# A selective-scan mixer: TensorE forms the drive term of four of its sixteen states, and GpSimd takes more of the output products

**Trace summary.** One profiled execution on the slowest core, in us unless ns is written; L12 is line 12 of the kernel. 1 busy time (PEld: TensorE's weight loads), 2 busy tenths in 40 slices (PEclk: granted clock), 3 DMA queues, 4 the chain that ended last, 5 costly groups with the idle time before them and its releaser, 6 DMA issues. The chain is left out here.

```text
span 3995.3 us, 46643 instructions
## 1 busy us (share of the span) xinstructions
PE 3294.7 (82%) x12666; PEld 2070.6 (52%) x12666; DVE 3593.4 (90%) x3917; ACT 2429.6 (61%) x4147; POOL 2658.3 (67%) x2119
## 2 busy tenths in 40 slices
PE   5878878787878778787878888788768999788998
PEld 2444444445444444444444444445436777456776
DVE  4999999999999999999999999999957888786786
ACT  4766575676667566655756575676535564575653
POOL 3898988989798888888898988989921110253110
PEclk7878878796878878687878878797779999898999
DMA  3020211202020211202020211202030113452112
GB/s 139 9 101 21 97 61 50 93 17 94 17 100 17 101 51 59 94 17 93 17 101 17 101 43 67 93 17 85 16 103 17 51 62 117 168 189 79 49 49 80
DMA packets 81582, 275.28 MB, mean 69 GB/s; under 512 B 15212, under 2 KB 24044, under 8 KB 64900
## 3 DMA queue, kind: packets, MB, share of 16 engines
q1 hardware_dynamic: 80516, 270.82, 18.5%
q10 hardware_dynamic: 768, 1.05, 0.1%
HBM read 229.90 MB, written 41.95 MB: 68 GB/s over the span
## 5 line engine op out<-in xcount | busy, mean ns | idle before, releaser
L644 POOL TENSOR_TENSOR slot<-dtu,b_rep 128x512 f32<-128x512 f32 x1536 | 1908.3, 1274 | 125.2 <-PE ysum L350 125.0
L350 PE MATMUL ysum<-ident,slot 128*128 128x128 f32 x6144 | 1091.1, 327 | 468.9 <-DVE slot L735 258.3
L535 ACT ACTIVATE state<-dt,aneg 128x512 f32<-128x512 f32 x1536 | 1046.1, 689 | 538.3 <-DVE slot L735 503.0
L350 PEld LDWEIGHTS ysum<-ident,slot 128*128 128x128 f32 x6144 | 854.9, 168 | 930.4 <-DVE slot L735 429.0
L735 DVE TENSOR_TENSOR slot<-state,c_rep 128x512 f32<-128x512 f32 x1248 | 839.0, 673 | 0.0
L727 DVE TENSOR_TENSOR_SCAN state<-state,carry,slot 128x512 f32<-128x512 f32 x624 | 792.3, 1280 | 3.6 <-ACT state L535 3.4
L727 DVE TENSOR_TENSOR_SCAN state<-state,slot 128x512 f32<-128x512 f32 x624 | 755.8, 1221 | 37.8 <-ACT state L535 37.8
L654 POOL TENSOR_TENSOR slot<-slot,c_rep 128x512 f32<-128x512 f32 x288 | 366.1, 1271 | 246.0 <-ACT carry L544 158.0
L544 ACT ACTIVATE carry<-state 128x1 f32<-128x1 f32 x624 | 103.1, 165 | 315.7 <-DVE slot L735 314.9
L1282 ACT ACTIVATE hid<-ph_l,bias_l 128x512 f32<-128x512 f32 x240 | 165.0, 691 | 207.5 <-PE ph_l L1080 206.2
L1080 PE MATMUL ph_l<-xh,w 128*128 128x512 f32 x720 | 216.5, 410 | 31.6 <-DVE xl L1506 11.3
(11 more groups left out here) (214 smaller groups left out, 4975.6 us busy)
## 6 DMA issues: line engine op xcount, KB each, us to landing
b_rep<-rows_of_b_and_c SPq DMA_DIRECT2D x64, 1024.0 KB, 4.7
c_rep<-rows_of_b_and_c SPq DMA_DIRECT2D x64, 1024.0 KB, 4.6
xres_l<-between_layers SPq DMA_DIRECT2D x18, 1536.0 KB, 10.1
xn_l<-between_layers SPq DMA_DIRECT2D x17, 1536.0 KB, 8.5
between_layers<-y SPq DMA_DIRECT2D x10, 1536.0 KB, 6.3
xn<-in_x SPq DMA_DIRECT2D x16, 768.0 KB, 4.4
xres<-in_x SPq DMA_DIRECT2D x16, 768.0 KB, 4.5
between_layers<-xres SPq DMA_DIRECT2D x16, 768.0 KB, 3.5
```

Source lines behind the costliest of these rows:

```text
L350: last = mm(ysum[:, cols], slot[:, (NS * k + n) % SLOTS, cols], ident[:], start=n == 0 and j == 0, stop=n == NS - 1, is_transpose=True, sk ...
L535: af(state[:, (NS * k + n) % BANKS], dt[:, k], ACT.Exp, scale=aneg[:, k, n:n + 1]).then_inc(exp_done, 1)
L644: tt(slot[:, q % SLOTS], dtu[:, k % 2], b_rep[:, n], ALU.mult).then_inc(dbu_done, 1)
```

**Old kernel.**

| what | value |
|---|---|
| time, median of 3 (range) | 3997.6 us (3991.24 to 4003.83) |
| the profiled execution | 3997.12 us, its span 3995.3 us |
| busy: VectorE / TensorE / GpSimd / ScalarE | 3593.4 / 3294.7 / 2658.3 / 2429.6 us |
| GpSimd, drives (1536 times 1274 ns) | 1908.3 us |
| GpSimd, products with C (288 times 1271 ns) | 366.1 us |
| VectorE, products with C (1248 times 673 ns) | 839.0 us |
| TensorE, sums of the states (6144 transposes) | 1091.1 us |
| VectorE idle ahead of its scans, 1000 to 2800 us | 32.4 us |

**Reference program.**

```python
dt = softplus(dt @ dt_proj_w.T + dt_proj_b)
def step(h, inp):
    dt_t, B_t, C_t, u_t = inp
    dA = jnp.exp(dt_t[..., None] * A)
    h = dA * h + (dt_t * u_t)[..., None] * B_t[:, None, :]
    y = jnp.einsum('bdn,bn->bd', h, C_t)
    return (h, y)
y = jnp.swapaxes(ys, 0, 1) + u * D
y = y * silu(z)
return y @ out_proj_w.T
```

**Patch.** Four of the 16 states (3, 7, 11 and 15) get their drive from TensorE. TensorE turns dt*u (four transposes for each tile of channels) and, once a chunk, the rows of B; ScalarE copies both to SBUF and forms 16 diagonal 128 x 128 matrices of B a chunk; a drive is then four fp32 matmuls of 128 columns, turned dt*u as weights against a diagonal, written to the step's PSUM bank four steps ahead of the scan. ScalarE's decay of these states goes to the SBUF slot instead. GpSimd makes 12 drives in 16 steps instead of 16, and multiplies six states with C instead of three; VectorE multiplies ten instead of 13. TensorE's sums of the states are reordered by `SUM_AT`, so that a state that GpSimd multiplies is summed some steps later. The places of the side work are moved, and waits follow the new uses of the banks.

```diff
@@ -26,24 +26,30 @@
 BX, BY, BZ = 0, 1, 2
 XROWS, XBC = 64, 32
 GROUP = 4
-POOL_N, POOL_LAG = (0, 2, 12), 7
-
-COPY_Y, TURN_Y_AT, GATED_Y_AT = 4, (26, 34, 50, 67, 89, 0), (33, 40, 55, 71, 95, 5)
+POOL_N, POOL_LAG = (0, 2, 6, 7, 9, 10), 7
+PE_N = (3, 7, 11, 15)
+SUM_AT = (3, 2, 5, 7, 9, 11, 10, 13, 9, 15, 15, 11, 12, 13, 15, 15)
+
+COPY_Y, TURN_Y_AT, GATED_Y_AT = 3, (25, 37, 49, 67, 80, 0), (32, 38, 57, 71, 88, 5)
 Y_IN = (BX, BZ, BY, BX, BX, BZ)
-OUT_IN, RES_AT = (BX, BY, BX), (11, 13, 18)
+OUT_AT, OUT_PER = (0, 1, 9), (2, 1, 2)
+OUT_IN, RES_AT = (BX, BY, BX), (7, 10, 17)
 LAST_OUT_AT, LAST_OUT_IN = 89, (BX, BY, BZ)
-MEAN_AT, CENTER_AT, SQUARE_AT, VAR_AT, RSTD_AT, SCALE_AT = 13, 18, 26, 20, 29, 29
-GATE_AT, GATE_IN = (17, 21, 32, 48, 64, 65), (BX, BZ, BY, BX, BY, BZ)
-IN_AT, IN_IN = (27, 29, 31, 39, 42, 43), (BY, BZ, BX, BX, BY, BZ)
-CONV_IN_AT, CONV_AT = (35, 38, 39, 44, 50, 51), (34, 35, 37, 44, 49, 50)
-SILU_AT = (30, 41, 54, 75)
+MEAN_AT, CENTER_AT, SQUARE_AT, VAR_AT, RSTD_AT, SCALE_AT = 13, 17, 25, 23, 30, 29
+GATE_AT, GATE_IN = (17, 20, 33, 50, 64, 71), (BX, BZ, BY, BX, BY, BZ)
+IN_AT, IN_IN = (29, 31, 32, 38, 41, 46), (BY, BZ, BX, BX, BY, BZ)
+CONV_IN_AT, CONV_AT = (36, 37, 39, 43, 47, 54), (35, 36, 37, 45, 47, 51)
+SILU_AT = (29, 41, 55, 78)
 SILU_CONV, SILU_GATE = ((), (0, 1, 2), (3, 4, 5), ()), ((0, 1), (2,), (3,), (4, 5))
-XP_AT, XP_COPY_AT = 48, 60
-DT_AT, DT_IN = (55, 60, 62, 63, 5, 11), (BX, BY, BZ, BX, BZ, BZ)
-DT_READ_AT = (64, 68, 70, 72, 11, 19)
-DT_ADD_AT = (72, 73, 74, 90, 19, 33)
+XP_AT, XP_COPY_AT = 52, 59
+DT_AT, DT_IN = (55, 58, 62, 64, 3, 15), (BX, BY, BZ, BX, BZ, BZ)
+DT_READ_AT = (62, 64, 68, 71, 10, 22)
+DT_ADD_AT = (68, 71, 73, 84, 27, 33)
 EARLY = 4
-DT_U_AT = 11
+DT_U_AT = 12
+TURN_U_AT, COPY_U_AT = (91, 6, 26, 41, 57, 75), (95, 16, 31, 48, 64, 80)
+TURN_B_AT, COPY_B_AT = 77, 81
+DIAG_AT = (89, 91, 93, 10)
 HALO_AT = 20
 
 
@@ -59,6 +65,28 @@
 def by_vector(c, q):
     k, n = q // NS, q % NS
     return (NS - len(POOL_N)) * (KT * c + k) + len([m for m in range(n + 1) if m not in POOL_N])
+
+
+def by_drive(c, q):
+    k, n = q // NS, q % NS
+    return (NS - len(PE_N)) * (KT * c + k) + len([m for m in range(n + 1) if m not in PE_N])
+
+
+def by_pe(c, q):
+    k, n = q // NS, q % NS
+    return len(PE_N) * (KT * c + k) + len([m for m in PE_N if m <= n])
+
+
+def by_sum(s, n):
+    return s - n + sorted(range(NS), key=lambda m: (SUM_AT[m], m)).index(n) + 1
+
+
+def out_at(m, k):
+    return OUT_AT[m] + k // OUT_PER[m] + (m == 0 and k == KT - 1)
+
+
+def b_row(n):
+    return len([m for m in range(n) if m not in PE_N])
 
 
 def mixer(nc, x, x1, bc, in_wT, conv_w, conv_b, xp_wT, dt_wT, dt_b, A_log, D, out_wT):
@@ -177,9 +209,10 @@
                     sp.wait_ge(bc_stored, 16 * (d + 1))
                     nc.sync.sem_inc(bc_seen, 1)
                 n = GROUP * j
+                o, g = b_row(n), GROUP - 1
                 if later(d):
-                    sp.wait_ge(dbu_done, STEPS * d - NS + n + GROUP)
-                sp.dma_start(b_rep[:, n:n + GROUP], bc[h, n:n + GROUP].unsqueeze(0).broadcast_to([P, GROUP, T])).then_inc(b_in[j], 16)
+                    sp.wait_ge(dbu_done, by_drive(d - 1, STEPS - NS + n + GROUP - 1))
+                sp.dma_start(b_rep[:, o:o + g], bc[h, n:n + g].unsqueeze(0).broadcast_to([P, g, T])).then_inc(b_in[j], 16)
 
             def spread_c(d, h, j):
                 n = GROUP * j
@@ -339,7 +374,8 @@
                         last.then_inc(out_full, 1)
 
             def sum_state(c, k, n):
-                if n == 0 and later(KT * c + k):
+                first, final = by_sum(n, n) == 1, by_sum(n, n) == NS
+                if first and later(KT * c + k):
                     pe.wait_ge(yt_copied, KT * c + k)
                 if n in POOL_N:
                     pe.wait_ge(pool_mult_done, by_pool(c, NS * k + n))
@@ -347,8 +383,8 @@
                     pe.wait_ge(mult_done, by_vector(c, NS * k + n))
                 for j in range(T // P):
                     cols = slice(j * P, (j + 1) * P)
-                    last = mm(ysum[:, cols], slot[:, (NS * k + n) % SLOTS, cols], ident[:], start=n == 0 and j == 0,
-                              stop=n == NS - 1, is_transpose=True, skip_group_check=True)
+                    last = mm(ysum[:, cols], slot[:, (NS * k + n) % SLOTS, cols], ident[:], start=first and j == 0,
+                              stop=final, is_transpose=True, skip_group_check=True)
                 last.then_inc(red_done, 1)
 
             def turn_y(c, h, k):
@@ -384,25 +420,85 @@
...
+            def turn_u(c, k):
+                pe.wait_ge(dtu_done, KT * c + k + 1)
+                if k == 0:
+                    pe.wait_ge(b_copied, c + 1)
...
+                for j in range(T // P):
+                    cols = slice(j * P, (j + 1) * P)
+                    last = mm(pz[:, cols], dtu[:, k % 2, cols], ident[:], start=True, stop=True, is_transpose=True)
+                last.then_inc(u_turned, 1)
...
+            def drive(b, h, q):
+                c = 2 * b + h
+                n = q % NS
+                pe.wait_ge(u_copied, KT * c + q // NS + 1)
+                if q < NS:
+                    pe.wait_ge(diag_b_set, len(PE_N) * c + PE_N.index(n) + 1)
+                if (q < BANKS) == (h == 1):
+                    pe.wait_ge(carried, STEPS * (b + h) + q - BANKS + 1)
+                elif later(STEPS * c + q, BANKS - 1):
+                    if (n - BANKS) % NS in POOL_N:
+                        pe.wait_ge(scan_done, STEPS * c + q - BANKS + 1)
+                    else:
+                        pe.wait_ge(mult_done, by_vector(c, q - BANKS) if q >= BANKS else by_vector(c - 1, q - BANKS + STEPS))
+                for j in range(T // P):
+                    cols = slice(j * P, (j + 1) * P)
+                    last = mm(state[:, q % BANKS, cols], dtu_t[:, cols], diag_b[:, PE_N.index(n), cols], start=True, stop=True)
+                last.then_inc(pe_dbu_done, 1)
+
             def scan(b, h, before, after):
                 c = 2 * b + h
                 d = c + 1
                 for q in range(STEPS):
-                    sum_state(c, q // NS, q % NS)
+                    for s in range(q - 2 * NS + 1, q + 1):
+                        if s // NS * NS + SUM_AT[s % NS] == q:
+                            if s >= 0:
+                                sum_state(c, s // NS, s % NS)
+                            elif before:
+                                sum_state(c - 1, (s + STEPS) // NS, s % NS)
+                    if (q + BANKS) % NS in PE_N:
+                        if q + BANKS < STEPS:
+                            drive(b, h, q + BANKS)
+                        elif after:
+                            drive(b + h, 1 - h, q + BANKS - STEPS)
...
@@ -525,6 +628,11 @@
                 s = STEPS * c + q
                 if n == 0:
                     act.wait_ge(dt_done, KT * c + k + 1)
+                if n in PE_N:
+                    if later(s, SLOTS - 1):
+                        act.wait_ge(red_done, by_sum(s - SLOTS, (n - SLOTS) % NS))
+                    af(slot[:, q % SLOTS], dt[:, k], ACT.Exp, scale=aneg[:, k, n:n + 1]).then_inc(exp_done, 1)
+                    return
                 if (q < BANKS) == (h == 1):
                     act.wait_ge(carried, STEPS * (b + h) + q - BANKS + 1)
                 elif later(s, BANKS - 1):
@@ -542,6 +650,27 @@
...
+            def copy_u(c, k):
+                act.wait_ge(u_turned, KT * c + k + 1)
+                if later(KT * c + k):
+                    act.wait_ge(pe_dbu_done, len(PE_N) * (KT * c + k))
+                af(dtu_t[:], pz[:], ACT.Copy).then_inc(u_copied, 1)
+
+            def copy_b(d):
+                act.wait_ge(b_turned, d + 1)
+                if later(d):
+                    act.wait_ge(diag_b_set, len(PE_N) * d)
+                rows = pz[:].rearrange("p (j r) -> p j r", r=P)
+                af(b_t[:], rows[:, :, XBC + PE_N[0]:XBC + NS:PE_N[1] - PE_N[0]], ACT.Copy).then_inc(b_copied, 1)
+
+            def set_diag(d, i):
+                act.wait_ge(b_copied, d + 1)
+                if later(d):
+                    act.wait_ge(pe_dbu_done, by_pe(d - 1, STEPS - NS + PE_N[i]))
+                for j in range(T // P):
+                    last = af(diag_b[:, i, j * P:(j + 1) * P], ident[:], ACT.Copy, scale=b_t[:, j, i:i + 1])
+                last.then_inc(diag_b_set, 1)
...
@@ -630,6 +775,8 @@
             def dt_u(c, h, k):
                 pool.wait_ge(dt_done, KT * c + k + 1)
                 pool.wait_ge(u_done, KT * (c + 1))
+                if later(KT * c + k, 1):
+                    pool.wait_ge(u_turned, KT * c + k - 1)
                 tt(dtu[:, k % 2], dt[:, k], u[:, h, k], ALU.mult).then_inc(dtu_done, 1)
 
             def drive(c, k, n):
@@ -640,8 +787,8 @@
                 if k == 0 and n % GROUP == 0:
                     pool.wait_ge(b_in[n // GROUP], 16 * (c + 1))
                 if later(s, SLOTS - 1):
```

(130 more changed lines are left out.)

**After the run.** The kernel now needs 3.8% less time.

The changed kernel takes 3852.35 us (median of 4 runs, 3846.91 to 3853.51) against 3999.07 us for the kernel before in the same runs (3991.24 to 4003.83): a ratio of 0.962, 95% interval 0.9607 to 0.9633. It is 147 us faster; 118 us were forecast (3,880 against 3997.6 us).

The account below looks back on a forecast made before the run. VectorE was taken to bound the mixer, about 2,900 of 3,997 us. Moving 288 products saves 173 us, giving about 3,825; 55 us of guessed waits for TensorE's drives make 3,880 likeliest, range 3,815 to 3,980.

Parts of the forecast that it names:

- VectorE is relieved of 288 x 0.60 = 173 us: In the mixer: three products with C in 16 steps leave VectorE, 173 us saved while VectorE stays fed, giving about 3,825 us.
- GpSimd, with 96 operations fewer, is no looser than before: GpSimd in the mixer: gives up 384 drives, takes 288 products, 122 us less work, but chunks shorten from 179 to 168 us.
- about 92% busy: GpSimd's forecast load in the changed mixer, over some 168 us a chunk instead of 179.
- TensorE fits, barely, because its clock rises: TensorE in the mixer: 173 us a chunk at clock 0.81 becomes about 150 us at 0.94, against VectorE's 168.
- priced like transposes of the same 128 columns: TensorE's 384 drives: 3,072 short instructions at 0.12 us each, estimated at 369 us.
- 55 us would be lost because drives queue behind projections and VectorE waits: Mixer: drives with a four-step lead queue behind projections, holding VectorE up a guessed 3 to 4 us a chunk.
- The strongest way to the other side, a clock that stays near 0.81,: TensorE: short matmuls cost 0.17 us each, 185 us a chunk, kernel about 4,090 us; chance of any slower result 0.09.

**Why the prediction was right.**

The main cause: **288 products with C left VectorE, the engine that bounds the mixer, and each had cost 0.60 us of its time.** VectorE's busy time fell by 173.5 us, from 3593.4 to 3419.9 us; with three of the six products put back on VectorE, and all else kept, the kernel took 4018.9 us, 0.4% more than the kernel before. The rest of the change makes that move possible and costs more than it brings: the one thing that it wins, 13.1 us behind the last scan, from output projections done earlier, is less than what it adds in idle time of VectorE.

- **VectorE is relieved of 288 x 0.60 = 173 us.** Right: 173.5 us. The spacing of two starts (0.60 us) was the price, not the mean duration of one product (0.67 us), which would have given 194 us.
- **GpSimd, with 96 operations fewer, is no looser than before.** Right, and it has room for the products only because of TensorE's drives: with six products on GpSimd and all drives still there, the kernel took 4146.7 us and GpSimd was busy 93 to 94%. The figure given for its load, about 92% busy, was a slip: the prediction's own numbers (512 of 600 us, less 122 us over 16 chunks, in 168 us instead of 179) give 86%. It is 85 to 87% in the two stretches from 1200 to 2400 us, the same as in the kernel before.
- **TensorE fits, barely, because its clock rises.** Right in the sum: 150 us a chunk were forecast at a clock of about 0.94. Busy 1051.2 of 1200 us, in chunks of about 172 us, are 151 us, at 0.95 to 0.96 where it was 0.81. That the sum is so close is luck in part, as two misses cancel. The drives were priced like transposes of the same 128 columns, 0.12 us an instruction at the low clock, some 20 us a chunk at the high one; they took 452.6 us, 0.147 us each and 28 us a chunk. All the rest took 123 us instead of some 129, as the sums of the states took 863 us, where their 1,091 us would be about 930 at the higher clock. The Trainium skill, "TensorE: Matmul & The Clock Gate", Part 1, says that the array runs at 1.2 GHz when idle and at 2.4 GHz when busy; the trace agrees in the mean, as the clock rose from 0.81 to 0.95 with 28% more TensorE instructions. The drives and the higher clock together gain nothing without the moved products: with three products on GpSimd the kernel has both, at a clock of 0.94, and took 4018.9 us. That there is little to spare was tested: every drive issued twice added 231 us of TensorE's busy time and 70 us to the kernel.
- **55 us would be lost because drives queue behind projections and VectorE waits.** This term was a guess and was mis-sized: VectorE's idle time rose by 29.9 us, and that accounts for 25 of the 28 us by which the time came out under the 3,880 forecast. The 29.9 us are 40.6 us more up to the last scan and 10.7 us less outside it, mostly from the output projections done earlier, which had no term. Nor was the mechanism the one that grew. VectorE does wait 52.9 us for drives between 200 and 2750 us, but its waits for decays in PSUM fell from 41.3 to 17.8 us and those for the turned y, 20.1 us, went away. What grew is the turn of the loop over chunk pairs: 41.2 us at six turns against 10.2 us before, 31 of the 40.6 us. With the loop written out the changed kernel took 3803.3 us, 49 us less, and the kernel before 3989.9 us, 13 us less; in that pair VectorE is idle for 139.0 against 132.6 us up to the last scan, so without the loop the change adds 6 us there instead of 41.
- **The strongest way to the other side, a clock that stays near 0.81,** did not happen: the mean clock of the changed kernel is 0.95, and the lowest in any run of a kernel with TensorE's drives was 0.928.

One part of the change had been given no weight, the order of the sums. With the sums in turn and all else kept the kernel took 4096.2 us, slower than the kernel before: a sum that waits for GpSimd's product holds back the drive behind it in TensorE's queue.

Still open: by what way a turn of the loop costs 6.9 us in the changed kernel and 1.7 us in the kernel before. The runs show what goes with it: VectorE lost 27.7 to 41.2 us at the six turns of all four looped kernels in which GpSimd makes six products, among them the one without any drive on TensorE (39.1 us), and 10.2 and 13.3 us in the two in which it makes three, among them the one with all of TensorE's drives and the new order. So the larger stall came with the products on GpSimd, and some 28 us (41.2 - 13.3) are a price of the move itself. How it comes about is not shown: the profile names a different releaser at each turn, or none, on VectorE and on TensorE. Instructions fetched again would fit the turn itself: the queues for instructions carried 4.03 MB in the changed kernel and 3.02 MB in it written out, 3.42 and 2.53 MB in the kernel before, and their packets crowd around the turns (13 in 30 us, against 2 and 4 in two stretches between turns). They do not fit the difference: the kernel before and the one with six products and no drives on TensorE both have 8 packets around a turn, and stand still for 1.6 and 6.8 us there.

**What to carry to other kernels.**

Price an operation taken off the bounding engine by the spacing of starts, and then ask which engine pays for its new place: here the move was worth 167 us, and it needed both a second move (drives from GpSimd to TensorE) to make room and a new order of TensorE's queue; without either one the kernel was slower than before. Once an engine feeds the bounding engine only a few steps ahead, nothing that waits for a slow third engine may stand ahead of the feed in its queue. Look also at the turn of every hardware loop in the trace: a few microseconds at each turn are hidden in a total of waits, and writing the loop out took 49 us off the changed kernel and 13 us off the kernel before.

**What the hardware showed that was not expected.**

- A turn of the hardware loop stopped VectorE for 6.6 to 7.1 us in the changed kernel (six turns, 41.2 us in all) and 1.6 to 1.8 us in the kernel before; with the loop written out it did not stop at these places. The Trainium skill, "Advanced Engine Details and Errata", Control Flow Timing, puts a compare-and-branch at about 108 ns and a branch that is always taken at about 51 ns; the stalls measured at the turns are far longer, so the branch by itself is not their cost.
- After the pause at a turn TensorE is slow: the eight instructions of one drive took 2.07 us at 1956.58 us, right after 2.61 us without work, against 1.06 us at 1602.88 us, in a run of work ahead of the turn before. The granted clock was 0.50 from 1956 to 1964 us, the 1.2 GHz level, and 1.00 from 1948 to 1952 us, the 2.4 GHz level. With the loop written out the drive at the place of the first turn took 1.13 us. So a turn of the loop also costs the array some of its clock just when VectorE waits for it.
- Which operand of the scan lies in PSUM makes no difference: with the decay in PSUM and the drive in SBUF the median scan took 1217 ns, and with the two exchanged 1218 ns.
